# Two specialised FFN loops behind one flag branch, with TensorE's jump back moved into the second layer

**Profiler page.** The page is one execution under the profiler, slowest core; times in us unless marked ns, Lnnn a source line. Parts: engine busy times, 40 slices in busy tenths (PEclk is TensorE's granted clock), DMA queues, the critical chain, the costliest instruction groups (busy, mean ns, idle before and its releaser), DMA issues.

```text
span 850.3 us, 11229 instructions
## 1 busy us (share of the span) xinstructions
PE 804.5 (95%) x4102; PEld 682.9 (80%) x4102; DVE 469.6 (55%) x1157; ACT 331.3 (39%) x498; POOL 87.2 (10%) x109
## 2 busy tenths in 40 slices
PE   8799999899998999999997999989999899999995
PEld 7678888688886888778886888868888688888785
DVE  5875375553765447653467445575465653756324
ACT  5672614326142352424425253252533426234110
POOL 3200010200112001200012000020010200102000
PEclk9899999999999999999999999999999899999998
DMA  9520000100001000010001000010000100000000
GB/s 346 205 77 0 3 1 3 52 1 2 2 2 52 1 2 2 3 51 2 2 4 36 17 2 2 3 52 0 3 1 3 52 0 3 1 3 27 2 1 27
DMA packets 10730, 22.28 MB, mean 26 GB/s; under 512 B 640, under 2 KB 8960, under 8 KB 9216
## 3 DMA queue, kind: packets, MB, share of 16 engines
q1 hardware_dynamic: 10624, 20.60, 6.8%
HBM read 16.40 MB, written 4.19 MB: 24 GB/s over the span
## 4 chain that ended last, share of the span: by engine, by line
PE 87%; DVE 5%; issue 4%; ACT 2%; DMA 1%; SPq 0%; POOLq 0%; DVEq 0%; POOL 0%
PE main L884 56%; PE main L860 9%; PE side L905 4%; PE side L766 4%; PE side L768 4%; PE side L767 4%; PE main L905 3%; PE side L788 2%; DVE hid_lo L511 2%; DMA stage<-in_w 1%; DVE gated L566 1%; PE side L831 1%; PE main L780 1%; DVE y_tok L539 1%; ACT gated L390 0%
## 5 line engine op out<-in xcount | busy, mean ns | idle before, releaser
L884 PE MATMUL main<-hid_hi,w 128*128 128x512 f32 x1024 | 409.5, 400 | 25.2 <-issue 25.2
L884 PE MATMUL main<-hid_lo,w 128*128 128x512 f32 x1024 | 405.5, 396 | 1.4 <-DVE hid_lo L511 1.4
L884 PEld LDWEIGHTS main<-hid_hi,w 128*128 128x128 f32 x1024 | 196.3, 192 | 73.9 <-issue 34.1
L405 ACT ACTIVATE hid_new<-main,scales 128x512 f32<-128x512 f32 x128 | 88.3, 690 | 365.5 <-PE main L884 365.1
L884 PEld LDWEIGHTS main<-hid_lo,w 128*128 128x128 f32 x1024 | 196.2, 192 | 39.8 <-DVE hid_lo L511 0.2
L576 DVE CAST hid_hi<-hid_new 128x512 fp32r<-128x512 f32 x128 | 54.9, 429 | 281.1 <-ACT hid_new L405 280.2
L860 PE MATMUL main<-fT_hi,w 128*128 128x512 f32 x256 | 99.9, 390 | 0.1
L860 PE MATMUL main<-fT_lo,w 128*128 128x512 f32 x256 | 99.7, 390 | 0.0
L511 DVE TENSOR_TENSOR hid_lo<-hid_new,hid_hi 128x512 fp32r<-128x512 f32 x128 | 88.7, 693 | 4.4
L390 ACT ACTIVATE gated<-main,scales 128x512 f32<-128x512 f32 x64 | 44.0, 688 | 71.4 <-PE main L860 71.4
L566 DVE SCALAR_TENSOR_TENSOR gated<-main,scales,gated 128x512 f32<-128x512 f32 x64 | 47.8, 747 | 19.1 <-PE main L860 18.0
(11 more groups left out here) (103 smaller groups left out, 1009.3 us busy)
## 6 DMA issues: line engine op xcount, KB each, us to landing
stage<-in_h SPq DMA_DIRECT2D x8, 1024.0 KB, 14.4
x_tok<-in_x SPq DMA_DIRECT2D x8, 512.0 KB, 4.1
out<-y_tok SPq DMA_DIRECT2D x7, 512.0 KB, 3.0
stage<-in_w SPq DMA_DIRECT2D x3, 1024.0 KB, 8.2
out<-y_tok SPq DMA_DIRECT2D x2, 256.0 KB, 2.1
dense_raw<-in_qk SPq DMA_DIRECT2D x1, 256.0 KB, 3.7
dense_raw<-in_ov SPq DMA_DIRECT2D x1, 256.0 KB, 4.9
w_scale<-in_w_scale SPq DMA_DIRECT2D x1, 128.0 KB, 6.2
```

Source lines behind the costliest of these rows:

```text
L405: act.activation(col(hid_new, o % 2), main[o % 4][:, :], ACT.Gelu, scale=scales[:, (n + 1) * HT + o:(n + 1) * HT + o + 1]).then_inc(gelu_s ...
L884: last = pe.matmul(main[o % 4][:, :], w_tile(f"h{n}", k, o * P, P), x, start=start, stop=stop)
```

**Old kernel.**

| What | Before |
| --- | --- |
| timed runs | 850.70, 852.12, 850.14 us; median 850.7 us |
| span of the profiled execution (its own time) | 850.3 us |
| TensorE products busy | 804.5 us, 95% of the span |
| TensorE weight loads busy (they overlap the products) | 682.9 us, 80% |
| VectorE busy | 469.6 us, 55% |
| ScalarE busy | 331.3 us, 39% |
| GpSimd busy | 87.2 us, 10% |
| mean granted clock of TensorE | 0.979 |
| instruction queue q8 | 100 packets, 1.64 MB |
| chain that ended last | TensorE 87%, VectorE 5%, issue 4%, ScalarE 2%, DMA 1% |

**Computes.**

```python
def attn(x, qk, ov):
    scores = einsum('bsd,de,bte->bst', x, qk, x) / sqrt(256)
    p = softmax(where(causal, scores, -inf))
    return einsum('bst,btd,de->bse', p, x, ov)

def lin(x, w, s):
    return einsum('bsi,oi->bso', x, w) * s

def ffn(x, ...):                                     # x: 256 features
    h = silu(lin(x, w1, s1)) * lin(x, w2, s2)        # 1024 hidden features
    h = gelu(lin(h, h1, t1))                         # 1024 x 1024
    h = gelu(lin(h, h2, t2))                         # 1024 x 1024
    return lin(h, w3, s3)                            # back to 256

x = x + layernorm(attn(layernorm(x)))
x = x + layernorm(ffn(layernorm(x)))
```

**Change tried.** TensorE no longer runs the shared three-way body. The flags of the four layers become two: one for the first layer of the first chunk alone, which is needed before all weights have come, and one over all weights. Behind a single branch on the second flag stands the whole loop over the chunks, once in the short form and once in the general one, without a branch inside. The loop is cut at another place: the first three output tiles of the second layer (the head) stand ahead of the loop for chunk 0, and at the end of each pass for the next chunk. So the jump back comes between the third and the fourth tile of the second layer, and not between the first and the second layer. The order of TensorE's products within the short form is the same. SyncE's queue follows with two flags and a semaphore of its own for the first streamed tiles; the other engines keep their bodies and loops.

```diff
-            def either(flag, pieces):
-                with pe.If_eq(flag, 0):
-                    pieces(False)
-                with pe.Else():
-                    pieces(True)
...
+            HEAD = 3
+
+            def layer_1_head(f, full):
+                for o in range(HEAD):
+                    hidden(f, 1, o, full)
+
+            def chunk(f, a, full):
+                for o in range(HEAD, 4):
+                    hidden(f, 1, o, full)
...
+                transposes(a, "x", xT_psum)
+                hidden(f, 1, 4, full)
+                queries(a)
...
+                for o in range(4, HT):
+                    hidden(f, 2, o, full)
+                transposes(a, "mid", fT_psum)
+                for j in range(TT):
+                    last_layer(f, j, full)
+                layer_0(a, full)
+                layer_1_head(a, full)
...
-                    either(flags[1], layer_1)
-                    either(flags[2], layer_2)
-                    if a is not None:
-                        transposes(a, "mid", fT_psum)
-                    either(flags[3], layer_3)
-                if a is not None:
-                    pe.wait_ge(fT_lo_set, DT * a + DT)
-                    either(flags[0], layer_0)
-                if f is None:
-                    read_flags(pe, flags, 1)
-                    wait_rounded(pe, len(pieces))
...
+            def every_chunk(full):
+                layer_1_head(0, full)
+                with pe.Fori(0, CHUNKS - 1) as i:
+                    chunk(i, i + 1, full)
+                chunk(CHUNKS - 1, None, full)
...
-            run(pe, body)
+            first_attention()
+            wait_rounded(pe, EARLY)
+            with pe.If_eq(first_flag, 0):
+                layer_0(0, False)
+            with pe.Else():
+                layer_0(0, True)
+            read_flag(pe, any_flag, 1)
+            wait_rounded(pe, len(pieces))
+            with pe.If_eq(any_flag, 0):
+                every_chunk(False)
+            with pe.Else():
+                every_chunk(True)
```

**Outcome.** Faster: a run takes 5.2% less time than it did.

The kernel now takes 805.84 us (median of 4 runs, 805.65 to 806.50) against 850.42 us for the kernel before: a ratio of 0.9479, 95% interval 0.9457 to 0.9501. The forecast was 831 us with a range of 817 to 844.

What follows compares the result with a forecast made beforehand. TensorE, busy 95% of the span, was taken to bound the kernel. Per chunk 5.6 - 0.5 - 2.2 is 2.9 us, six times 17.4 us; with 2 us from the last chunk, 850.7 - 19.4 gives about 831 us, range 817 to 844.

Steps and rivals of the forecast that it cites:

- the sign: Whole kernel: the change makes it faster, chance 0.90; within 0.2% 0.05, slower 0.05.
- That one gap per pass, at the jump back, sets the loss: Start of the second layer after six jumps back: gaps about 23.6 us, with low clock 33 us in all.
- That the jump keeps 2.2 us of its cost at the new place: Jump back three tiles into the second layer: an estimated 2.2 us of it stays unhidden per chunk.
- That products ahead can hide a jump: At the jump's new place: queued products hide part of it, how much no row shows; 2.2 us estimated left.
- a gap of 2.2 us: At the jump's new place: the 2.2 us left per chunk is too short to lower the clock.
- That leaving the loop had no gap: Start of the second layer: leaving or first entering the loop shows no such gap, so the jump back causes it, not data.
- Half a microsecond of waiting for VectorE at each start of the second layer: Start of the second layer: VectorE's last low half then binds, leaving 0.5 us of waiting per chunk.
- About 2 us from the last chunk: Last chunk, before the last layer: a jump over a branch goes with its 2.8 us, some 2 us gained.
- The rival, slower at 853 us: Jump costs the same 3.9 us and low clock at its new place, plus 0.5 us waiting: 853 us; slower, chance 0.05.

**Why the prediction had the sign right and the gain at less than half.**

**The main cause.** The loop with both forms of every FFN layer is too long to stay loaded in TensorE, so its code was fetched anew in every pass; the loop with the short form alone is loaded once. This is shown by the old kernel with nothing changed but the general forms behind its branches, which never run here, made one product long: it took 806.6 us against 849.5 us of the unchanged kernel and 805.8 us of the changed one, and from 200 to 700 us its instruction queue moved nothing, where the kernel before had moved 62 packets, 1.02 MB. That length is enough without any branch was shown by the short loop with two chunks a pass in place of one: its code was fetched again in every pass, a gap of about 2 us came back at each of its two jumps back, and it took 813.0 us. The record of the jump back itself, as an instruction of TensorE's sequencer, agrees: its median is 4.6 us in the kernel before and 0.21 us in the changed one.

**That one gap per pass, at the jump back, sets the loss: right in the main.** The forecast took six gaps of 3.73 to 4.34 us, 23.6 us in all, as lost on the path that sets the end, with about 1.7 us of low clock behind each. All of it came back. The low stretches as the windows of the kernel before have them (4.20 us at 0.59, 4.32 at 0.60, 4.74 at 0.64, 4.91 at 0.67, 5.13 at 0.72, 9.62 at 0.68) cost, each by its length times what its clock lacks, 11.3 us; the last is longer than the others. 23.6 and 11.3 are 34.9 of the 39.5 us that the seven passes lost. The other 4.6 us, which the forecast put at nothing, lie in shorter stretches, such as the 0.37 us of idle time before 202.48 us, and no run takes them apart.

**That the jump keeps 2.2 us of its cost at the new place: the step that failed.** The forecast took the jump back for a cost that stays, less what the products ahead of it hide. What failed is that it stays: in the changed kernel the jump back lasted 0.21 us and left no gap, because the code behind it was at hand. With the jump put back at its old place in the new loop the kernel took 806.07 us, so that the place is worth nothing there. This term alone was 13 us of the forecast, six times 2.2.

That products ahead can hide a jump was right, but the forecast's 2.2 us does not come out of it. With both forms back in the loop and the jump at its new place the kernel took 847.27 us, with gaps of 4.7 to 5.2 us: the products ahead covered a jump over a general form, 3.9 us in the first pass, and the jump back of 4.6 us behind it lay bare. Where 48 products were put between those two jumps, in a kernel of 836.19 us that still fetched its loop, a jump back of 3.3 to 3.6 us was hidden whole. Nor is a gap of 2.2 us sure to leave the clock alone, as the forecast had it: with two chunks a pass the clock fell to 0.64 behind a gap of 1.91 us, and behind one of 2.19 us it did not.

The profile before had the row that tells the two readings apart, its instruction queue of 100 packets and 1.64 MB, of which 62 came in 500 us of the loop; the forecast did not use it. That leaving the loop had no gap, while jumping back had one, was read as a property of the jump; it is one of the code that has to be at hand behind it.

**Half a microsecond of waiting for VectorE at each start of the second layer: oversized.** In the trace after, TensorE's weight loads waited for VectorE's low halves (hid_lo) seven times for 1.6 us in total, and its products not at all. The first product that needs VectorE's last low half has fifteen products of the second layer ahead of it, and 15 times 0.23 us is 3.4 us; the low half ends 3.3 us after the first of them starts. The forecast had given them 2.8 us, from 154.2 to 157.0. This term was 3 us of the forecast.

**About 2 us from the last chunk: too small.** It gave 5.7 us. The 2.80 us ahead of the last layer went, as forecast, with 0.18 us left in that layer; a second gap of 1.43 us, which the profile before put down to VectorE's hid_lo near the start of the third layer, went too, and so did a stretch of low clock that the first gap had left behind:

```profile
834.32:838.00 3.68, 3.68 (x19) 3.68 (x19) 0.17 (x1) 0.00 (x0) 0.00 (x0) 0.54 0.02 4
```

That is 2.62 + 1.43 + 1.7 us, by the same sums. These gaps are not owed to the branch alone, as the forecast had it, nor to the length alone. A jump over a general form of 3.6 us lies ahead of each of them, and a block of code was fetched at each; but with both forms and the branches back and the jump at its new place the last chunk had such jumps too, of 3.6 and 3.4 us, and neither gap. Why they stood where they did in the kernel before is open.

**The rival, slower at 853 us,** supposed that the jump costs the same at its new place. With both forms in the loop it came close, 847.27 us with gaps of 4.7 to 5.2 us; it is the short loop that took its ground away.

**What a jump waits for.** The Trainium skill, "Runtime: NRT & Kernel Launch", section "Instruction fetch mechanics", says that each engine's instruction memory is refilled in blocks of 16 KiB and that a taken branch to code outside a window of two pages has to wait for a fetch. The first agrees with 1.64 MB in 100 packets, and the second with the 4.6 us that a jump back took in the long loop. A pass of two chunks moved 10 packets, so by estimate one chunk is about 5 blocks: more than two pages, and yet its jump back fetched nothing, took 0.21 us and left no gap. There the measurement decides: on TensorE a loop of that length stays. The same section of the Trainium skill gives TensorE 128 KiB, eight such blocks; the 13 packets of a pass before and the estimated 10 of two chunks lie above it, the estimated 5 below, but no run here looked for the limit itself.

**What to carry to other kernels.**

A gap at the head of a loop that no operand explains should be read beside the instruction queue: if its packets grow with the number of passes, the loop is too long to stay loaded, and what helps first is to take out of it what never runs (here a general form behind a flag, given a loop of its own). The sequencer's row of the jump back, 4.6 us or 0.21 us here, tells whether its code was at hand. A branch in a loop costs little by itself, here about 0.5 us for all of them (806.6 against 806.1 us), but the code it jumps over counts towards the length; so does unrolling, which cost 7 us here with two chunks a pass. If a loop has to be long, its jumps should lie apart, with products between them that wait for nothing (836.2 us against 847.3 us here).

**What the runs showed of the hardware that was not expected.**

Two jumps to code not at hand cost more close together than apart: gaps of 4.7 to 5.2 us with the jump over a branch right ahead of the jump back, 2.7 us in a pass with 48 products between the two, and 1.9 and 2.2 us for a jump back alone in the loop of two chunks. As instructions of the sequencer these jumps differ less: 3.2 to 3.9 us each, and 4.6 to 5.2 us for a jump back right behind another jump. What differs more is how long TensorE still had products. In the loop with both forms and the jump back at its new place it ran dry 4.2 us after the sequencer had come to the first jump (160.1 to 164.4 us); in the kernel before, 1.2 us after it had come to the jump back (153.0 to 154.2 us).

The transfer of the code is not the whole of the gap. In the kernel before, from 152.0 to 154.2 us, the instruction queue started two packets, whose share of 16 engines comes to 3.4 us:

```profile
q8 instruction: 2, 0.03, 9.6%
```

The second started after 154.0 us. A view puts a packet's whole time where it starts: for the 0.2 us from there to 154.2 us the share of 16 engines comes to 2.1 us, so that this packet ended near 156.2 us, inside the gap:

```profile
q8 instruction: 1, 0.02, 66.0%
```

From 154.2 to 158.2 us, through nearly the whole gap, no further one starts; its view has data alone:

```profile
q1 hardware_dynamic: 392, 0.40, 29.9%
```

The jump back lasted from 153.0 to 157.6 us, so the sequencer stayed in it for about 1.4 us after the code had come. What it waited for then no view shows.

Gaps of nearly one length left the clock in different states: behind the 1.91 us in the loop of two chunks it fell, and behind the 2.19 us it did not. The windows of these two places:

```profile
348.19:352.50 4.31, 4.31 (x13) 3.39 (x14) 1.73 (x3) 1.78 (x2) 0.00 (x0) 0.64 0.56 161
...
545.04:549.50 4.46, 4.46 (x20) 3.70 (x21) 1.45 (x3) 2.02 (x3) 0.00 (x0) 1.00 0.64 204
```
